# Attention of a graph network: selecting one-hots compared anew from broadcast slot nodes in place of being stored and loaded

## The diff under test

The score stage no longer stores `sel`, and nothing there waits for that store. The attention stage loads the broadcast slot nodes as the score stage does, in two buffers, and VectorE compares them with the partition's number, as a new first step of its order. `sel` has two buffers there in place of four.

```diff
 def ranked_max_phase(nc, k, moved):
-        sel_kept = [ph.sem(f"sel_kept{u}", 16) for u in range(NU)]
...
-                def keep_sel(row, u):
-                    first, n = UNITS[u][0], size(u)
-                    eng.wait_ge(sel_ready, by_unit(row, u))
-                    eng.sem_inc(issuing, 1)
-                    eng.dma_start(k.kept_sel[bass.ds(row, 1), :, first * 2 * P:(first + n) * 2 * P]
-                                  .rearrange("a p c -> p (a c)"),
-                                  sel[u % 2][:, 0:n, :, :].rearrange("p t w e -> p (t w e)")).then_inc(sel_kept[u], 16)
...
                     for u in range(NU):
                         load(row, u)
-                        if u >= 1:
-                            keep_sel(row, u - 1)
-                        elif before is not None:
-                            keep_sel(before, NU - 1)
...
                 def select(row, u):
...
-                    eng.wait_ge(sel_kept[(u - 2) % NU], row * 16 + (32 if u >= 2 else 16))
...
 def attend_first_phase(nc, k, moved):
-        sel = [ph.sb(f"sel{u}", [P, b - a, 2, P], BF16) for u, (a, b) in enumerate(UNITS)]
+        nodes = [ph.sb(f"nodes{i}", [P, LONGEST * 2 * P], BF16) for i in range(2)]
+        sel = [ph.sb(f"sel{i}", [P, LONGEST, 2, P], BF16) for i in range(2)]
...
-                        eng.wait_ge(gathered, by_unit(row, u - NU))
+                        eng.wait_ge(sel_ready, by_unit(row, u - 2))
                         eng.sem_inc(issuing, 1)
-                        eng.dma_start(sel[u][:].rearrange("p t w e -> p (t w e)"),
-                                      k.kept_sel[bass.ds(row, 1), :, first * 2 * P:(first + n) * 2 * P]
-                                      .rearrange("a p c -> p (a c)")).then_inc(sel_in[u], 16)
+                        eng.dma_start(nodes[u % 2][:, 0:n * 2 * P],
+                                      k.slot_rows[bass.ds(row * SLOTS + first, n), :, :].rearrange("t w e -> (t w e)")
+                                      .unsqueeze(0).to_broadcast([P, n * 2 * P])).then_inc(nodes_in[u], 16)
...
             def _(eng):
+                def select(row, u):
+                    n = size(u)
+                    eng.wait_ge(nodes_in[u], row * 16 + 16)
+                    eng.wait_ge(gathered, by_unit(row, u - 2))
+                    eng.tensor_scalar(sel[u % 2][:, 0:n, :, :].rearrange("p t w e -> p (t w e)"),
+                                      nodes[u % 2][:, 0:n * 2 * P], k.lane[:], None, ALU.is_equal)\
+                       .then_inc(sel_ready, 1)
...
-                staged(eng, (0, lower), (1, message), (3, add_half), n=NU)
+                staged(eng, (0, select), (1, lower), (2, message), (3, add_half), n=NU)
...
                 def lower(row, u):
-                    eng.wait_ge(sel_in[u], row * 16 + 16)
+                    eng.wait_ge(sel_ready, by_unit(row, u))
```

More of the change, by code:

```diff
@@ L1359, in _ @@
                 by_pairs(eng, row_of)
-                keep_sel(CH - 1, NU - 1)
                 keep_scores(CH - 1, 1)
-                for u in range(NU):
-                    eng.wait_ge(sel_kept[u], 16 * CH + 16)
                 for half in range(2):
@@ L1526, in attend_first_phase @@
         acc = [ph.ps(f"acc{i}", [P, 512], F32) for i in range(2)]
-        hot_in, sel_in = ([ph.sem(f"{n}{u}") for u in range(NU)] for n in ("hot_in", "sel_in"))
+        hot_in, nodes_in = ([ph.sem(f"{n}{u}") for u in range(NU)] for n in ("hot_in", "nodes_in"))
+        sel_ready = ph.sem("sel_ready", NU)
         scores_in = [ph.sem(f"scores_in{i}") for i in range(2)]
@@ L1633, in lower @@
                         last = eng.matmul(psM[u % 2][:, j * 3 * H:(j + 1) * 3 * H].rearrange("p (n h) -> p n h", h=H),
-                                          sel[u][:, j, SRC, :], peaks, start=True, stop=True)
+                                          sel[u % 2][:, j, SRC, :], peaks, start=True, stop=True)
                     last.then_inc(lowered, 1)
@@ L1640, in gather @@
                         for n in range(3):
-                            last = eng.matmul(psV[u % 2][:, j * D:(j + 1) * D], sel[u][:, j, DST, :],
+                            last = eng.matmul(psV[u % 2][:, j * D:(j + 1) * D], sel[u % 2][:, j, DST, :],
                                               flat(k.kv[:, chunk_at(row, s), n, QW:]), start=(n == 0), stop=(n == 2))
@@ L2250, in program @@
     k.kept_src = nc.dram_tensor("kept_src", (CH, P, SLOTS * P), BF16, kind="Internal").ap()
-    k.kept_sel = nc.dram_tensor("kept_sel", (CH, P, SLOTS * 2 * P), BF16, kind="Internal").ap()
     k.kept_logits = nc.dram_tensor("kept_logits", (CH, P, SLOTS * H), F32, kind="Internal").ap()
```

## The computation

```python
s, t = (edge_index[0], edge_index[1])
q_e = q[s] * QK_SCALE
k_e = k[t]
v_e = v[t]
deg = jax.ops.segment_sum(jnp.ones((e,), x.dtype), s, num_segments=n)
q_e = q_e * (deg[s] ** (-0.5))[:, None, None]
compat = jnp.einsum('ehd,ehd->eh', q_e, k_e)
m = jax.ops.segment_max(compat, s, num_segments=n)
ex = jnp.exp(compat - m[s])
denom = jax.ops.segment_sum(ex, s, num_segments=n)
attn = ex / (denom[s] + 1e-16)
msg = (v_e * attn[..., None]).reshape(e, DIM)
out = jax.ops.segment_sum(msg, s, num_segments=n)
```

## Where the time went without the edit

| | |
|---|---|
| time, median of 3 runs | 6255.34 us (6251.61 to 6257.12) |
| the profiled execution's own time | 6257.23 us |
| its span in the profile | 6255.5 us |
| VectorE busy | 4737.7 us (76%) |
| TensorE busy, matmuls | 4205.9 us (67%) |
| ScalarE busy | 2482.6 us (40%) |
| GpSimd busy | 2198.6 us (35%) |
| DMA, over the span | 1466.54 MB, 234 GB/s |

### Profiler output for the unedited kernel

How to read it: one execution, slowest core, us unless ns; L and a number is a source line. 1 busy time by engine, 2 the same in 40 slices (tenths; PEclk the granted TensorE clock), 3 DMA queues, 4 the chain that set the end, 5 groups by cost and what they waited for, 6 DMA issues and landing times. The chain is left out here.

```text
span 6255.5 us, 221519 instructions
## 1 busy us (share of the span) xinstructions
PE 4205.9 (67%) x76964; PEld 3636.2 (58%) x77160; DVE 4737.7 (76%) x9087; ACT 2482.6 (40%) x8161; POOL 2198.6 (35%) x2033
## 2 busy tenths in 40 slices
PE   3566637996885888446676676677775566666666
PEld 3456536885884666335555555566664455555555
DVE  7999988997556999677888888799998444444444
ACT  0000005774884777246666666200000233333333
POOL 0355520001663777246666666444442000000000
PEclk6677768998998999767777777799998788888888
DMA  7600006995884666179999999899996555555553
GB/s 305 253 0 0 0 8 245 335 337 195 251 252 134 204 206 206 63 267 366 372 372 370 369 373 374 300 348 347 348 348 216 174 191 186 187 188 186 189 184 128
DMA packets 796470, 1466.54 MB, mean 234 GB/s; under 512 B 331790, under 2 KB 419358, under 8 KB 790096
## 3 DMA queue, kind: packets, MB, share of 16 engines
q1 hardware_dynamic: 744784, 1412.43, 64.2%
q0 software_dynamic: 51584, 52.90, 2.5%
HBM read 903.11 MB, written 561.90 MB: 234 GB/s over the span
## 5 line engine op out<-in xcount | busy, mean ns | idle before, releaser
L723 POOL DMA_INDIRECT edge_rows<-p_ranked_rows,p_ranked_index x686 | 795.3, 1159 | 458.4 <-DMA p_ranked_rows<-in_edge_attr 252.8
L937 ACT CAST p_conv_counts<-p_conv_psA 128x512 bf16<-128x512 f32 x1274 | 732.6, 586 | 240.0 <-PE p_conv_psA L958 198.7
L1850 DVE TENSOR_TENSOR p_message_raw<-p_message_psG,p_message_edge 128x896 f32<-128x896 f32 x196 | 200.8, 1025 | 683.5 <-PE p_message_psG L1906 683.5
L970 PE MATMUL p_conv_acc<-table,p_conv_counts 128*128 128x192 bf16 x5096 | 633.6, 246 | 57.1 <-DVE sums L917 57.1
L1880 ACT COPY p_message_sel_src<-p_message_psT 128x1792 bf16<-128x1792 bf16 x196 | 302.9, 1546 | 909.3 <-PE p_message_psT L1897 909.3
L1450 ACT ACTIVATE p_ranked_unused<-p_ranked_psR 128x128 bf16<-128x128 f32 x2548 | 663.2, 321 | 0.0
L131 DVE TENSOR_TENSOR p_conv_hot<-iota_twice,by_dst 128x512 bf16<-128x512 bf16 x1862 | 640.9, 417 | 8.4 <-PEq L104 4.5
L1450 ACT ACTIVATION_READ_ACCUMULATOR p_ranked_unused<-p_ranked_psR 128x1 f32 x2548 | 617.0, 254 | 0.0
L958 PE MATMUL p_conv_psA<-p_conv_hot 128*128 128x128 bf16 x5096 | 550.9, 219 | 41.0 <-DMA p_conv_hot<-kept_dst 26.8
L1473 PE MATMUL p_ranked_psQK<-qm,p_ranked_sel 128*128 (+1 forms) x7644 | 424.7, 184 | 130.5 <-DVE p_ranked_sel L1376 130.2
L723 POOL DMA_INDIRECT edge_rows<-p_attend_rows,p_attend_index x338 | 356.3, 1054 | 409.2 <-DMA p_attend_rows<-in_edge_attr 316.2
(11 more groups left out here) (308 smaller groups left out, 10262.5 us busy)
## 6 DMA issues: line engine op xcount, KB each, us to landing
kept_dst<-p_conv_hot SPq DMA_DIRECT2D x637, 256.0 KB, 2.4
p_message_hot<-kept_dst SPq DMA_DIRECT2D x637, 256.0 KB, 2.9
p_conv_hot<-kept_dst SPq DMA_DIRECT2D x343, 256.0 KB
hidden<-slot_rows SPq DMA_DIRECT2D x98, 896.0 KB
kept_sel<-p_ranked_sel SPq DMA_DIRECT2D x98, 896.0 KB
p_attend_sel<-kept_sel SPq DMA_DIRECT2D x98, 896.0 KB, 6.4
edge_rows<-sums SPq DMA_DIRECT2D x7, 11648.0 KB, 95.3
kept_src<-p_layer_hot SPq DMA_DIRECT2D x637, 128.0 KB
```

Source lines behind the costliest of these rows:

```text
L723: eng.indirect_dma_start(k.edge_rows, bass.IndirectOffsetOnAxis(self.index[b][:, t:t + 1], 0), self.rows[b][:, t, :], None, bounds_check=k ...
L937: eng.copy(flat(counts[counts_of[b]][:]), psA[bank_of[b]][:]).then_inc(copied, 1)
L970: last = eng.matmul(acc[:, 0:3 * width].rearrange("p (a n c) -> p a n c", a=1, n=3), counts[counts_of[b]][:, j, :], table[:, inner, :, 0:w ...
L1850: eng.tensor_tensor(raw[u % 2][:, 0:n * D], psG[u % 2][:, 0:n * D], flat(edge[half][:, at:at + n, :]), ALU.add).then_inc(added, 1)
```

## A guess before measuring

The prediction took full DMA engines to bound the score stage, and VectorE together with full DMA engines the attention stage. Compares added and score-stage gain subtracted: 6255 + 210 - 145 = 6320 us, range 6250 to 6390 us.

## Timing with the edit

Run time went up by 1.8%.

| | before | after |
|---|---|---|
| time, median of 3 runs | 6255.34 us | 6370.66 us (6366.46 to 6373.6) |
| span of the profiled execution | 6255.5 us | 6364.7 us |
| VectorE busy | 4737.7 us | 4934.2 us |
| DMA, over the span | 1466.54 MB | 1299.53 MB |

The ratio is 1.0185, with a 95% interval of 1.0162 to 1.0208: the kernel is slower by 115 us. It moves 167 MB less and is slower all the same.

A forecast was written before the change was run, and what follows sets the result against it.

The forecast's parts named there:

- the mechanism that the prediction named: A trade: the attention stage's added VectorE compares cost 210 us, the score stage's relieved DMA engines give back about 145 us.
- The attention stage pays for every compare: Attention stage: VectorE, busy 189.06 of every 200 us, gets one compare more per unit; of 213 us nearly all added, 210 us.
- The relief of the DMA engines there gives nothing back: Attention stage: one load is swapped for another of the same size, and relieving the DMA engines there gains nothing.
- The score stage leaves the limit of the DMA engines: Score stage: without the one-hot store, the DMA engines, share 1.01 at 370 GB/s, should come out of saturation.
- the gain of the score stage: Score stage: removing the store gives about 145 us, between 130.2 and 204 us of waits, nearer the lower.
- The lower bound: Score stage: TensorE's 130.2 us of waits for the compared one-hots, taken as the lower end of the gain.
- the upper one: Score stage: VectorE's 204 us idle before its compares until the loads landed, the most expected back.
- The way to the other side: Score stage falls about 250 us to VectorE's work, attention stage hides some 20 us of compares: about 6198 us; faster, chance 0.13.

## Afterwards

### Why the prediction held, and which of its steps missed

The kernel took 6371 us where 6320 us was forecast with a range of 6250 to 6390 us, slower as forecast. The direction came by the mechanism that the prediction named. The size missed: 65 us more was forecast and 115 us more came, and the range held that by its width, with 19 us to spare. The cause of the outcome is that the change adds VectorE work to the attention stage, where VectorE already sets the pace, and gets back less than half as much in the score stage. With the store put back into the changed kernel, so that only the attention stage is new, it took 201.7 us more than the kernel before; with the store taken out of the kernel before and no compares added, 90.2 us less.

**The attention stage pays for every compare.** The prediction had VectorE set the pace there, and nearly all of the compares' own time added: 210 us. Measured: 202 us, with 198 us more VectorE work and 3.5 us more idle time. The compares' own durations add up to 213 us, and what is missing from that fits an overlap between neighbours: a compare to which the profile gives 1.14 us is followed by the next VectorE instruction after 1.05 us, from 4402.11 to 4403.16 us. The Trainium skill, page "VectorE: DVE Perf Modes", section "The perf-mode tier table", lists `tensor_scalar` on bf16 data in SBUF, the kind of instruction that the compare is, in its 4x mode, the highest of the table. At the 0.96 GHz of the page's section "Specifications", four elements a cycle make 0.26 ns an element, an estimate. This case's trace agrees: compares of 3584 and 1792 elements took 1151 and 696 ns, 0.254 ns an element. Even at that rate a compare is not free on the engine that sets the pace.

**The relief of the DMA engines there gives nothing back.** This held. In that stage the DMA share fell from 0.98 to 0.84 and VectorE's idle time did not shrink. With half of each compare left out, the stage got 43 us shorter of the 79 us that VectorE was spared; the rest became waits for the loads of the nodes. So the loads are the next limit there, close behind. Whether more buffers would move that limit wasn't tried.

**The score stage leaves the limit of the DMA engines.** This held too. Their share fell from 1.01 to 0.72, and VectorE's waits for the loads from 204 us to 21. It was the traffic that cost, and not the hold of the store on its two buffers: a store of as many bytes from a table that nobody writes, with no wait on it, took 6459 us, as did the real store put back (6460 us). The four kernels with that traffic in the score stage, reordered or not, all moved 370 or 371 GB/s in that stage. The Trainium skill, page "DMA: Bandwidth & Descriptors", section "Specifications", gives about 358 GB/s as a core's limit of HBM, half of what two cores share. Here one core runs, the measured rate lies a little above, and the measurement decides.

**The term that was mis-sized is the gain of the score stage.** The prediction put it at "about 145 us", between VectorE's 204 us of waits for the loads and TensorE's 130.2 us of waits for the one-hots. The stage gave 92 us. The lower bound was read too high, and the upper one left out the next limit.

First, the 130.2 us hold one wait of 59.4 us at the start of the stage, before its first unit, which the store does not make: the kernel after has it too, 58.1 us. Without it TensorE had waited 71 us, nearer to the 92 us that came.

Second, the prediction said of TensorE that "the rest of its time is its own work and its exchange with ScalarE, which the change leaves alone", and did not price it. The change did leave it alone: TensorE stood still for ScalarE for 255 us before and 248 us after. But so it became the limit, at 1167 us for the stage (5.95 us a unit), while VectorE needs only 1004 us. VectorE's wait for ScalarE's ranks rose from 40 to 128 us and ate nearly half of the relief. That it was the exchange was shown by reordering: with two of the rank matmuls of each unit issued ahead of the gathers and read by ScalarE meanwhile, the changed kernel went from 6371 to 6279 us, and that wait from 127.5 to 0.2 us. The granted clock rose with it, from 0.80 to 0.88 in that stage, and how much of the 91 us is the clock's was not separated. The same reordering in the kernel before gave 8 us (6249 beside 6257 us), hardly more than the noise, since there the DMA engines bound the stage (share 1.01, and 1254 us for the stage beside 1259).

**The way to the other side did not come.** This was the prediction's rival, a faster kernel. It had the score stage fall to VectorE's own work, 250 us less, with TensorE at a higher clock, and some 20 us of the compares hidden in gaps of the attention stage. The granted clock in the score stage rose only from 0.76 to 0.80. With the exchange opened as well, the stage did come within 67 us of VectorE's work (1067 us beside 1000 us), and even then the change costs 30 us over the kernel before with the same reordering.

### What to carry to other kernels

Recomputing in place of storing and loading gives back, in the stage that stored, no more than the way down to that stage's next limit; and it costs nearly its full engine time where the recomputing engine sets the pace. So add up the change by stages, and in the stage that is relieved ask how long it takes at its second limit. A sum of waits is a rough guide to a gain: VectorE's 204 us for the loads promised twice the 92 us that came, as another wait took their place. Look at its longest wait first: one at the start of the stage was 59.4 of TensorE's 130.2 us. A reordering that does next to nothing in a stage full of DMA can be worth much once the traffic is gone (8 us and 91 us here), so it should be tried again after such a change.

### What the runs showed of the hardware that was not expected

TensorE's granted clock fell where TensorE had no more work than before. In the attention stage it was 0.96 in the kernel before and 0.84 in the kernel after, with as many matmuls (12700), as means over stretches at the two levels of 1.2 and 2.4 GHz. The waits of TensorE for VectorE over that stage add up to 118 us before and to 310 us after; before, it also waited 100 us for the loads of the one-hots. With half of each compare left out the clock was 0.89. VectorE set the pace there, so this cost nothing that shows. In the score stage the clock was 0.76 with the store, 0.80 without it, and 0.88 without it and reordered.

A DMA share near 1 does not say by itself that the DMA engines set the pace. It was 1.01 in the score stage of the kernel before, where taking the traffic out gave 90 us, and 0.98 in its attention stage, where VectorE was busy 748 us of 795.
